# Blocked compaction tables, one set of feed-forward transposes and moved value products in a metaformer layer

**Trace summary.** How to read it: one execution, slowest core, us unless ns; L and a number is a source line. 1 busy time by engine, 2 the same in 40 slices (tenths; PEclk the granted TensorE clock), 3 DMA queues, 4 the chain that set the end, 5 groups by cost and what they waited for, 6 DMA issues and landing times.

```text
span 658.5 us, 8633 instructions
## 1 busy us (share of the span) xinstructions
PE 493.9 (75%) x2713; PEld 363.5 (55%) x2720; DVE 458.1 (70%) x1155; ACT 264.5 (40%) x401; POOL 170.8 (26%) x144
## 2 busy tenths in 40 slices
PE   0799999887599999996000003599999999999980
PEld 0566666565255554443000002479899889889980
DVE  5668885298314699999878997688677776766510
ACT  2477777356334366665342100242322332332200
POOL 4200000000226446442200521500531531441141
PEclk9999999799579999999555555599999999999995
DMA  9840000000205569988976000300210210210010
GB/s 292 278 154 0 0 0 0 1 0 1 80 16 93 96 122 292 241 239 177 276 277 240 0 0 8 90 0 1 65 33 33 65 41 26 64 49 25 25 49 16
DMA packets 33771, 57.08 MB, mean 87 GB/s; under 512 B 3654, under 2 KB 24140, under 8 KB 33612
## 3 DMA queue, kind: packets, MB, share of 16 engines
q1 hardware_dynamic: 20300, 37.73, 16.4%
q0 software_dynamic: 13440, 18.96, 14.4%
HBM read 32.93 MB, written 23.74 MB: 86 GB/s over the span
## 4 chain that ended last, share of the span: by engine, by line
PE 58%; DVE 25%; issue 6%; DMA 4%; ACT 2%; DVEq 1%; POOL 1%; SPq 0%; ACTq 0%; POOLq 0%
PE ps L1311 16%; PE ps L1325 16%; PE ps L1160 15%; DMA rows<-in_x 3%; PE ps L1156 3%; DVE stats L867 3%; PE ps L1172 3%; DVE unused L890 3%; DVE vabs L802 2%; DVE qmax L841 2%; PE ps L1296 2%; DVE arena L1024 2%; DVE rows L858 1%; DVE arena L980 1%; DVE arena L983 1%
## 5 line engine op out<-in xcount | busy, mean ns | idle before, releaser
L440 POOL TENSOR_TENSOR arena<-arena 128x512 f32<-128x512 f32 x36 | 47.5, 1409 | 175.7 <-ACT arena L582 175.7
L1160 PE MATMUL ps<-wq_s,arena 128*128 128x256 f32 x288 | 86.0, 421 | 0.7 <-ACT arena L590 0.7
L646 ACT ACTIVATE act_out<-ps,b_s 128x512 f32<-128x512 f32 x72 | 49.5, 688 | 91.3 <-PE ps L1311 91.3
L1160 PE MATMUL ps<-wv_s,arena 128*128 128x256 f32 x288 | 86.0, 423 | 0.0
L1325 PE MATMUL ps<-w_hi,hid_hi 128*128 128x256 f32 x288 | 81.4, 283 | 0.0
L1325 PE MATMUL ps<-w_hi,hid_lo 128*128 128x256 f32 x288 | 80.8, 281 | 0.0
L1325 PE MATMUL ps<-w_lo,hid_hi 128*128 128x256 f32 x288 | 80.8, 280 | 0.0
L468 POOL DMA_INDIRECT got<-token_table,idx_get x36 | 37.4, 1038 | 129.9 <-DVE res L1106 105.4
L1311 PE MATMUL ps<-ln_hi,w_hi 128*128 128x512 f32 x144 | 58.2, 404 | 2.4 <-ACT ln_lo L659 1.2
L1160 PEld LDWEIGHTS ps<-wq_s,arena 128*128 128x128 f32 x288 | 50.5, 196 | 15.0 <-ACT arena L590 2.1
L1160 PEld LDWEIGHTS ps<-wv_s,arena 128*128 128x128 f32 x288 | 51.3, 198 | 13.5 <-issue 1.1
(11 more groups left out here) (167 smaller groups left out, 934.0 us busy)
## 6 DMA issues: line engine op xcount, KB each, us to landing
token_table<-rows SPq DMA_DIRECT2D x18, 520.0 KB, 3.9
rows<-in_x SPq DMA_DIRECT2D x18, 512.0 KB, 5.5
rows<-in_x POOLq DMA_DIRECT2D x18, 512.0 KB, 7.9
out_tokens<-vabs SPq DMA_DIRECT2D x18, 512.0 KB, 6.3
arena<-in_inv_basis SPq DMA_DIRECT2D x18, 256.0 KB, 2.8
w_raw<-in_w SPq DMA_DIRECT2D x2, 1024.0 KB, 6.2
arena<-in_fwd_basis SPq DMA_DIRECT2D x1, 1242.0 KB, 7.4
got<-token_table,idx_get POOLq DMA_INDIRECT x36, 2.9
```

Source lines behind the costliest of these rows:

```text
L440: pool.tensor_tensor(squares[h][:, 0, :], squares[h][:, 0, :], squares[h][:, 1, :], ALU.add).then_inc(s3_sum, 1)
L646: act.activation(act_out[:, t % 4, :], ps[:, 2 + t % 2, :], ACT.Gelu_apprx_tanh, bias=b1_s[:, t:t + 1]).then_inc(s5_gelu, 1)
L1160: ins = pe.matmul(o, lhs[:, h * CHUNK + j * P:h * CHUNK + (j + 1) * P], w[:, h, :], start=False, stop=h == HALVES - 1)
```

**Starting point.**

| stretch, us | what | PE busy | DVE busy | ACT busy | POOL busy | granted PE clock |
|---|---|---|---|---|---|---|
| 17 to 116 | stage 1 | 94.93 | 71.75 | 69.35 | 4.30 | 1.00 |
| 116 to 134 | its end | 14.93 | 6.21 | 6.28 | 0.00 | 0.81 |
| 134 to 165 | stage 2 | 25.37 | 28.14 | 19.87 | 0.00 | 1.00 |
| 165 to 179 | coefficients, first inversion | 7.11 | 6.23 | 3.34 | 2.52 | 0.59 |
| 179 to 227 | stage 3, first steps | 47.70 | 17.67 | 20.75 | 19.44 | 0.91 |
| 227 to 317 | stage 3 | 75.44 | 86.04 | 53.50 | 45.12 | 0.97 |
| 317 to 342 | its end | 0.08 | 18.90 | 12.88 | 1.28 | 0.50 |
| 342 to 363 | radix search | 1.43 | 17.44 | 5.79 | 0.49 | 0.50 |
| 363 to 412 | search, tables, first gather | 6.57 | 41.14 | 0.93 | 15.77 | 0.50 |
| 412 to 437 | first chunk of stage 5 | 17.96 | 16.94 | 9.26 | 9.38 | 0.70 |
| 461 to 628 | stage 5 | 167.00 | 115.56 | 51.04 | 56.05 | 1.00 |

**Computes.**

```python
# spectral part, on v = layernorm over channels of x
a = abs(v); q = floor(255 * (a - min(a)) / ptp(a))           # per channel, over all pixels
FQ = abs(ifft2(fft2(q) * high_pass_mask))                    # a few low frequencies are left out
query = conv1x1(FQ, Wq, bq)
gate  = max over the rows of query (the softmax over a batch of one is 1)
value = conv1x1(v, Wv, bv)
x = x + value + value * gate
# feed-forward part, on tokens t, s = layernorm(t)
w = s @ wr + br
sel = indices of the largest 4607 of w
y[sel] = (gelu(s[sel] @ w1 + b1) @ w2 + b2) * w[sel]
t = t + s + y
```

**Patch.**

- **End of stage 1.** The last normalise of the last step moves ahead; the three value products of the last step leave the end of stage 1. The first runs behind the coefficient matmuls, the second and third in step 0 of stage 3 ahead of the first and second query.
- **Radix search.** Candidate 0 is always passed and is not compared; the last round has one candidate in place of seven.
- **Tables.** The one-hot tables have blocks of 8 tiles with the tile innermost; the 128-wide one is the product of a 16-wide and an 8-wide one. POOL has no part in them.
- **Weight remainders.** They move from POOL to DVE, in quarters, in the wait for the first gathered tiles and behind it.
- **Feed-forward transposes.** Tokens are transposed once as float32, and split into high (ACT) and low (DVE) afterwards; before, both parts were split first and transposed each.

```diff
@@ scalar
-            for b in range(THIRDS):
-                stage1(STEPS - 1, b, sd=False)
-            for b in range(2):
-                stage1(STEPS, b, new=False, held=b < 1, sd=False)
+            hold_v(STEPS - 2, 2)
+            normalise(STEPS - 1, 0)
+            normalise(STEPS - 1, 1)
+            keep_value(STEPS - 2, 1)
+            hold_v(STEPS - 1, 0)
+            normalise(STEPS - 1, 2)
+            hold_v(STEPS - 1, 1)
+            keep_value(STEPS - 2, 2)
+            hold_v(STEPS - 1, 2)
...
+            keep_value(STEPS - 1, 0)
...
                             squares_of(k, b + 1)
+                            if isinstance(k, int) and k == 0:
+                                keep_value(STEPS - 1, b + 1)
...
-            def high(f, b):
-                c = THIRDS * f + b
-                act.wait_ge(s5_ln, c + 1)
...
-                act.activation(lnt_hi[:, :, :], ln_tok[:, :, :], ACT.Copy).then_inc(s5_lnhi, 1)
-            def channels_low(f, b):
-                c = THIRDS * f + b
-                act.wait_ge(s5_tr, 2 * (c + 1))
-                act.activation(ln_lo[b][:, :, :], ps[:, 6:8, :], ACT.Copy).then_inc(s5_chlo, 1)
+            def channels_high(f, b):
+                act.wait_ge(s5_tr, THIRDS * f + b + 1)
+                for h in range(HALVES):
+                    act.activation(ln_hi[b][:, h, :], ps[:, tr_bank(b) + h, :], ACT.Copy).then_inc(s5_chhi, 1)
@@ tensor
-            with pe.Fori(1, STEPS - 1) as k:
+            with pe.Fori(1, STEPS - 2) as k:
                 stage1(k)
+            for b in range(2):
+                transpose1(STEPS - 2, b + 1)
+                value(STEPS - 2, b)
+            transpose1(STEPS - 1, 0)
             transpose1(STEPS - 1, 1)
+            value(STEPS - 2, 2)
             transpose1(STEPS - 1, 2)
-            value(STEPS - 1, 0)
-            for b in range(1, THIRDS):
-                value(STEPS - 1, b)
...
                 pe.matmul(ps[:, i, 0:C], const(f"sel_{i}")[0:3 * NFUN, :], sums, start=True, stop=True).then_inc(s2_coef, 1)
+            value(STEPS - 1, 0)
             pe.wait_ge(s2_done, 1)
...
                         invert(k, b + 1)
+                    if isinstance(k, int) and k == 0 and b + 1 < THIRDS:
+                        value(STEPS - 1, b + 1)
                     query(k, b)
...
-            for t in range(TILES):
-                if t % TPS == 0:
-                    pe.wait_ge(s4_hot, t // TPS + 1)
-                ins = pe.matmul(ps[:, 1, 0:2 * FT], oh_lo[:, t, :], oh_id[:, t, :], start=t == 0, stop=t == TILES - 1)
+            for k in range(BLOCKS):
+                pe.wait_ge(s4_hot, k + 1)
+                for j in range(BLOCK):
+                    ins = pe.matmul(ps[:, 1, 0:2 * FT], oh_lo[:, k, :, j], oh_id[:, k, :, :, j].rearrange("p i s -> p (i s)"),
+                                    start=k == 0 and j == 0, stop=k == BLOCKS - 1 and j == BLOCK - 1)
...
-                        for j in range(TPC):
-                            ins = pe.transpose(ps[:, bank + h, j * P:(j + 1) * P].bitcast(f32r), src[:, j, h * P:(h + 1) * P], ident_r[:, :])
-                    ins.then_inc(s5_tr, 1)
+                        ins = pe.transpose(ps[:, tr_bank(b) + h, j * P:(j + 1) * P], ln_tok[:, j, h * P:(h + 1) * P], ident)
+                ins.then_inc(s5_tr, 1)
...
             transpose5(0, 0)
-            pe.wait_ge(w_parts, 2)
-            hidden(0, 0)
+            hidden(0, 0, range(0, 5))
             transpose5(0, 1)
+            hidden(0, 0, range(5, HT))
@@ vector
             for r in range(len(SHIFTS)):
-                c = cand[r % 2].bitcast(f32)
-                link(dve.tensor_tensor(cmp_t, u_w.rearrange("p (a t) -> p a t", a=1).broadcast_to([P, CAND, TILES]),
-                                       c.rearrange("p (j a) -> p j a", a=1).broadcast_to([P, CAND, TILES]), ALU.is_ge))
+                n = candidates(r)
+                c = cand[r % 2].bitcast(f32)[:, 1:n]
+                link(dve.tensor_tensor(cmp_t[:, 1:n, :], u_w.rearrange("p (a t) -> p a t", a=1).broadcast_to([P, n - 1, TILES]),
+                                       c.rearrange("p (j a) -> p j a", a=1).broadcast_to([P, n - 1, TILES]), ALU.is_ge))
...
-            dve.tensor_tensor(oh_hi, constb("iota")[:, 0:FT].rearrange("p (a s) -> p a s", a=1).broadcast_to([P, TILES, FT]), by_tile(hi_b),
-                              ALU.is_equal).then_inc(s4_hi, 1)
-            dve.wait_ge(s4_hi, 1)
-            dve.tensor_scalar(oh_id[:, :, FT:2 * FT], oh_hi, const("part"), None, ALU.mult)
-            for t in range(TILES):
-                ins = dve.tensor_scalar(oh_lo[:, t, :], constb("iota"), lo_f[:, t:t + 1], None, ALU.is_equal)
+            dve.tensor_tensor(oh_mid, each_block(MID), each_digit(mid_b, MID), ALU.is_equal)
+            dve.tensor_tensor(oh_low, each_block(LOW), each_digit(low_b, LOW), ALU.is_equal)
+            link(dve.tensor_tensor(oh_hi, each_block(FT), each_digit(hi_b, FT), ALU.is_equal))
+            dve.tensor_tensor(oh_id[:, :, 0, :, :], oh_hi, each_digit(constb("iota")[:, 0:TILES], FT), ALU.mult)
+            dve.tensor_scalar(oh_id[:, :, 1, :, :], oh_hi, const("part"), None, ALU.mult)
+            for k in range(BLOCKS):
+                dve.tensor_tensor(oh_lo[:, k, :, :].rearrange("p (m l) t -> p m l t", l=LOW),
+                                  oh_mid[:, k, :, :].rearrange("p m (a t) -> p m a t", a=1).broadcast_to([P, MID, LOW, BLOCK]),
+                                  oh_low[:, k, :, :].rearrange("p (a l) t -> p a l t", a=1).broadcast_to([P, MID, LOW, BLOCK]),
+                                  ALU.mult).then_inc(s4_hot, 1)
...
+            def first_layer_low(i):
+                cs = slice(i * HID // 4, (i + 1) * HID // 4)
+                dve.tensor_tensor(w1_lo[:, :, cs], w1_raw[:, :, cs], w1_hi[:, :, cs].bitcast(f32), ALU.subtract).then_inc(w_parts, 1)
...
                 for j in range(TPC):
                     if first:
+                        first_layer_low(j)
                         dve.wait_ge(tile_in[j], 16)
...
+            def channels_low(f, b):
+                for h in range(HALVES):
+                    dve.wait_ge(s5_chhi, HALVES * (THIRDS * f + b) + h + 1)
+                    dve.tensor_tensor(ln_lo[b][:, h, :], ps[:, tr_bank(b) + h, :], ln_hi[b][:, h, :].bitcast(f32), ALU.subtract).then_inc(s5_chlo, 1)
@@ gpsimd
-            pool.wait_ge(w_hi, 2)
-            for raw_w, hi, lo in ((w1_raw, w1_hi, w1_lo), (w2_raw, w2_hi, w2_lo)):
-                pool.tensor_tensor(lo[:, :, :], raw_w[:, :, :], hi[:, :, :].bitcast(f32), ALU.subtract).then_inc(w_parts, 1)
...
-            pool.wait_ge(s4_hi, 1)
-            pool.tensor_tensor(oh_id[:, :, 0:FT], oh_hi, by_tile(constb("iota")[:, 0:TILES]), ALU.mult).then_inc(s4_oht, 1)
```

More of the change, by code:

```diff
@@ L54 @@
 NOSLOT = 8191
+LOW = 8
+MID = P // LOW
+BLOCK = 8
+BLOCKS = TILES // BLOCK
 def frequencies():
@@ L94, with layer_kernel @@
 NCB = 4 * P
-def layer_kernel(nc, x, wq, wv, bq, bv, wr, b2, br, w1, b1, w2, const_f, const_i, const_b, fwd_basis,
+def layer_kernel(nc, x, wq, wv, bq, bv, wr, b2, br, w1, b1, w2, const_f, const_i, const_b, digits, fwd_basis,
                  inv_basis, out):
@@ L149, in layer_kernel @@
         arena = sb("arena", [P, 10752], until=early)
+        digit_of = sb("digit_of", [P, FT, BLOCK], bf16, until=early)
         bias_f = sb("bias_f", [3, 2 * C], until=early)
@@ L188, in layer_kernel, with each_digit, each_block @@
         rows_by_step = rows[:, :, :, :].rearrange("p b (k j) n -> p b k j n", j=TPC)
-        def by_tile(v):
-            return v.rearrange("p (t a) -> p t a", a=1).broadcast_to([P, TILES, FT])
+        def each_digit(v, n):
+            return v.rearrange("p (k a t) -> p k a t", a=1, t=BLOCK).broadcast_to([P, BLOCKS, n, BLOCK])
+        def each_block(n):
+            return digit_of[:, 0:n, :].rearrange("p (a s) t -> p a s t", a=1).broadcast_to([P, BLOCKS, n, BLOCK])
         rows_by_pair = rows[:, :, :, :].rearrange("p b (i j) n -> p b i j n", j=2)
@@ L202, in layer_kernel, with tr_bank, candidates @@
         ident = const("ident")
+        def tr_bank(b):
+            return 6 if b == 1 else 0
+        def candidates(r):
+            return CAND if SHIFTS[r] else 2
         def words(at_, *dims, dt=f32):
@@ L227, in layer_kernel @@
         inv = [words(9216 + 512 * b, 1024, dt=bf16).rearrange("p (s n) -> p s n", s=2) for b in range(THIRDS)]
+        unused = words(8192, TPC, C, dt=bf16).rearrange("p (j c) -> p j c", c=C)
         u_w = words(0, TILES)
@@ L238, in layer_kernel @@
         gt_m, eq_m, rank_t, sel_t, tmp_t = (words(900 + 80 * i, TILES) for i in range(5))
[L239 to L244, removed]
+        slot_i = words(1400, TILES, dt=i32)
+        parts_i = words(1480, 3 * TILES, dt=i32)
+        parts_b = words(1700, 3 * TILES, dt=bf16)
+        hi_b, mid_b, low_b = (parts_b[:, i * TILES:(i + 1) * TILES] for i in range(3))
```

(90 more changed lines are left out.)

40 lines of the change are left out of this document (10 added, 30 removed).

**Predicted.** It took the kernel as a chain of stages, with the change touching joints and one long DVE stretch; -10 + 4 - 7 - 2.5 - 8 - 3.5 - 2 - 2 = -31, from 656.6 to about 626 us, between 615 and 640.

**Effect.** New time over old: 0.9644, so faster.

The changed kernel takes 633.39 us (median of four runs, 629.88 to 635.17) against 656.66 us for the kernel before: the ratio is 0.9644 with a 95% interval of 0.9602 to 0.9685, a gain of 23 us. The profiled execution took 629.88 us, the fastest of the four, and the one of the kernel before 660.18 us, slower than its median. So the two traces lie 30.3 us apart (spans of 658.5 and 628.2 us), 7 us more than the medians.

What follows compares the result with a forecast made beforehand.

Steps and rivals of the forecast that it cites:

- POOL holding up DVE: Threshold search: without POOL's weight remainders, two small DVE steps of 4.22 and 3.05 us return to 0.17 us each: -7.
- Smaller rounds: Threshold search: seven instead of eight candidates and a short last round: -2.5 us.
- The tables: One-hot tables on DVE: about 18,000 elements take 10 to 18 us; counted -8, one chance in four of only -2.
- a warning about strided weights: Selection matmuls read weights at every eighth element; at 0.5 us a tile instead of 0.06 that adds 32 us.
- End of stage 1 and start of stage 3: Last extremes end near 122 instead of 133.6 us, -10; moved value products return in stage 3, +4.
- the price of the moved products: Stage 3: first product fits PE's 6.37 us idle, two delay the queries by 5 to 9 us; counted +4.
- Start of the feed-forward stage: Last gathered tile to first hidden product: one transpose set and half copies save 3.5 us; gap before second chunk closes, -2.
- Steady part: Feed-forward, PE never idle: sixteen transposes in 1.32 us become eight float32 ones of 1.04 us: -2 over seven chunks.
- the joint: End of stage 1 into stage 3: -10 us from earlier extremes, +4 us from the moved value products.

**Why the prediction was right about the gain, and where two of its steps were wrong.**

The change made the kernel 23 us faster (633.39 against 656.66 us, ratio 0.9644), and the main cause is what happens from the first step of the threshold search on: search, tables and feed-forward stage. In two executions of the changed kernel that part took 294.8 and 295.1 us, against 317.1 us in the one trace of the kernel before, 22 us less. The largest single piece, 7 to 9 us, is that POOL no longer holds DVE up in the search, and a run of its own shows it. The other pieces (tables 4.7, steady products 3.6, gather to first product 3.4, smaller rounds 2.8, first two chunks 2.0 us) are read from the same instructions in the traces before and after. With the reordering of stages 1 and 3 undone, and all else changed, the kernel still took 631.8 us (ratio 0.9619), so that reordering contributed nothing that can be measured; the intervals of the two ratios leave room for some 5 us either way. The forecast of 626 us, between 615 and 640, named the right direction and a range that held, with a sum of -31 us for a measured -23.

- **POOL holding up DVE (predicted -7, measured -7 to -9): right.** Before the change two DVE steps of eight elements took 3.05 and 4.22 us in the search, while POOL formed the weight remainders (the weights less their high parts). In the changed kernel all such steps take 0.17 us. With this subtraction put back on POOL, and DVE's quarters of it gone, they took 4.47 and 4.23 us, and the kernel took 640.8 us against 632.2 us on the same chip (ratios 0.9742 to 0.9840 and 0.9604 to 0.9686). The stalls were 6.9 us before the change and 8.4 us when put back. The Trainium skill, "SBUF — State Buffer", section "Who interferes with whom", says that a DVE instruction with two SBUF inputs contends with a GpSimd instruction that reads SBUF, and that the later one is blocked for the whole of the earlier. The trace agrees: both stalled steps have two SBUF inputs and end when one of POOL's two instructions of about 4.5 us ends, and the steps with one input in between kept their 0.16 to 0.23 us. The prediction saw only these two stalls. In the tables before the change a DVE instruction with one input, 2592 bfloat16 elements multiplied by a scalar, took 5.26 us: it began 0.04 us before a POOL instruction of 4.53 us and ended 0.69 us after it. In the changed kernel the same operation took 1.55 us. That looks like a third stall, counted under the tables below; no run shows it by itself.
- **Smaller rounds (predicted -2.5): right.** The search took 38.07 us and takes 28.37, 9.7 us less with the term above; 6.9 us of it is the two stalls.
- **The tables (predicted -8, measured -4.7): right on DVE, wrong on the path.** The prediction weighed whether bfloat16 products with adjacent values run at two elements a cycle, and they do: 2592 elements in 1.51 us, nine times 1024 in 5.50 us. That agrees with the Trainium skill, "VectorE: DVE Perf Modes", section "The perf-mode tier table (the rule you actually need)", which gives `tensor_tensor` twice the base rate for bfloat16 in SBUF. The step that failed is that the list of tokens would come when the tables are done. DVE took 8.9 us less, but PE became the limit: its 72 selection matmuls took 9.94 us, 138 ns each, and DVE waited 5.21 us for them, 4.2 us more than before. The prediction had a warning about strided weights, but put it on the wrong operand. With the moving operand adjacent and the weights still at every eighth value the 72 matmuls took 5.52 us, 77 ns each, which was DVE's pace; with the weights adjacent and the moving operand strided eight took 1.20 us, 150 ns each. With both adjacent, before the change, twelve took 0.90 us, 75 ns each. So the moving side sets the price, and strided weights cost little: with the moving operand strided, the time from one start to the next is 127 ns with adjacent and 136 ns with strided weights, an estimate from the two groups less the 0.31 us of their last matmul. The Trainium skill, "SBUF — State Buffer", section "Door 1: The DMA port swizzle", says in its box on cachelines that SBUF has 16-byte lines, and that each access that crosses to a new one pays a penalty. Eight bfloat16 values are 16 bytes, so every strided access here is such a one. The moving side agrees (75 against 138 ns), and the weight side shows no more than the 9 ns between these two estimates.
- **End of stage 1 and start of stage 3 (predicted -10 and +4, so -6; measured about 0): wrong.** The last extremes ended at 121.1 us in place of 133.6, as said. But 4.3 us of these 12.5 are not the new order's: with the old order in the otherwise changed kernel they ended at 129.3 us, where PE happened to stay at the full clock. The failed step is the price of the moved products. The prediction counted a product as two groups of four matmuls, and it has four groups: 5.1 us (four times 1.27) at the full clock and 9.3 us (four times 2.33) at the low one. Two products ahead of the queries cost 10 us or more and not 5 to 9, and at the low clock the first no longer fits into the idle time. With the three products put back at the end of stage 1, and the early transposes kept, the kernel took 628.0 us (ratio 0.9544): leaving them there makes stage 2 end 4.0 us later and saves 4.6 us by the second query of stage 3, from which on six traces run alike to the search (151.3 to 151.7 us). In the first trace of the changed kernel luck hid the error, as PE ran products and queries at 2.4 GHz throughout; in the second trace of the same program the second product and its neighbours ran at 1.2 GHz from 165.7 to 174.5 us and the search began 5.2 us later.
- **Start of the feed-forward stage (predicted -3.5 and -2, measured -3.4 and -2.0): right.** From the list of tokens to the first hidden product it is 9.82 us and was 13.18. All of it lies behind the last gathered tile, as predicted: from its normalisation to the first hidden product 1.5 us and 4.9 before. Besides the one set and the half copies, each tile is now transposed while the next one is awaited. The gap ahead of the second chunk is gone.
- **Steady part (predicted -2, measured -3.6): right in kind, too small.** PE bounds it, and a chunk takes 23.39 us and took 23.89. The eight float32 transposes took 0.87 us between the neighbouring products, and not the 1.04 us that the prediction used; the sixteen before took 1.32 us. That is 0.45 of the 0.50 us a chunk.

The remaining part of the gap between -31 and -23 us is thus the joint (6 us), the tables (3.3 us) and the end behind the last hidden products (1.0 us longer), less the steady part's 1.6 us. The difference of the two first traces, 30.3 us, would have seemed to bear the sum out, and is 7 us too large: the traced execution of the kernel before took 660.2 us, above its median of 656.7, and that of the changed kernel 629.9 us, the fastest of four.

What stays open: whether the kernel with the moved products is slower than the one with them put back by the 4 us of the medians. The intervals of the two ratios (0.9604 to 0.9686, and 0.9474 to 0.9614) overlap by 0.001, and the two were timed on different chips. Whether the long DVE row of the tables was a stall was not tried by itself. How a table that is adjacent on PE's moving side and cheap for DVE to write would do was not tried.

**What to carry to other kernels.**

Before an operand is laid out for DVE, look at who reads it: a layout that doubled DVE's rate on the tables (5.50 us in place of 11.78) slowed the matmuls behind it from 75 to 138 ns, and 4.2 of the 8.9 us gained on DVE went into a wait. A helper engine that is off the path can still hold up the one that is on it, and a row of eight elements that takes 4 us is the sign. When work is moved into a gap, count all its groups, and compare the gap (6.37 us of idle PE) with the whole of what is moved (15 us of products), because what does not fit lands on the stage behind.

**What the runs showed of the hardware.**

- **Strided bfloat16 writes of DVE are very slow.** The same product of 2592 elements took 1.51 us with adjacent writes and 11.31 us with a step of 144 bytes; of 1024 elements 0.61 us and 4.55 us with a step of 256 bytes. That is 4.4 ns an element, four times the 1.1 ns of the product that made a table before the change (2592 elements in 2.86 us).
- **PE's moving operand at a step of 16 bytes** costs 138 ns in place of 75 for 72 columns at 1.2 GHz. Weights with the same step and an adjacent moving operand took at most 77 ns, which was DVE's pace.
- **The same program meets the low clock in different places.** With the old order of stage 1 one trace has PE at 1.2 GHz after 3.07 us of idle time (four matmuls in 2.08 us), and another has it at 2.4 GHz after 3.07 us of idle time (1.13 us). In the second trace of the changed kernel the clock fell at 163.8 us, where a matmul of 0.38 us became one of 0.58, and PE's longest idle time in the 8 us before was 1.07 us. With the remainders back on POOL PE stood idle for the same 1.07 us there, and the clock stayed at 2.4 GHz. The times of the kernel before, 652.8 to 660.7 us on two chips, go with it: the runs of 654 us and less have a mean granted clock of 0.889 to 0.892, and those of 658 us and more 0.878 to 0.883. The one pair of traces from before and after the change differs by 7 us more than the medians do, so a stage's gain is not to be read from one pair alone.
